# Gated expert biases: one fp16 pass over split parts in a 32 row tile, in place of an fp32 product

**Profile.** One profiled execution on the slowest core, in us unless ns is written; L12 is line 12 of the kernel. 1 busy time (PEld: TensorE's weight loads), 2 busy tenths in 40 slices (PEclk: granted clock), 3 DMA queues, 4 the chain that ended last, 5 costly groups with the idle time before them and its releaser, 6 DMA issues. The chain is left out here.

```text
span 2477.7 us, 49238 instructions
## 1 busy us (share of the span) xinstructions
PE 2182.4 (88%) x15501; PEld 1041.0 (42%) x15501; DVE 1836.3 (74%) x5634; ACT 1254.5 (51%) x2587; POOL 675.0 (27%) x700
## 2 busy tenths in 40 slices
PE   4456699949999994899999999999999985999998
PEld 4445547735555551233333333333333322555554
DVE  7799825548888874777777778778777745887886
ACT  2254415513333331577777777777777761333332
POOL 5443202213343331111111111111111101333433
PEclk8778899979999996899999999999999996999999
DMA  6000000030000000111111111111111101000000
GB/s 211 0 1 0 0 0 1 1 133 1 0 0 0 0 1 23 45 45 45 44 42 43 40 43 41 45 42 44 45 45 45 41 6 35 26 17 25 17 25 26
DMA packets 87016, 77.22 MB, mean 31 GB/s; under 512 B 32447, under 2 KB 77215, under 8 KB 86191
## 3 DMA queue, kind: packets, MB, share of 16 engines
q1 hardware_dynamic: 86838, 75.00, 10.2%
HBM read 49.21 MB, written 25.73 MB: 30 GB/s over the span
## 5 line engine op out<-in xcount | busy, mean ns | idle before, releaser
L1293 DVE CUSTOM_DVE_ANT_0 b_biased<-b_s_ps,b_bias_tab 128x512 bf16<-128x512 f32 x1024 | 666.1, 688 | 213.2 <-PE b_s_ps L1425 191.1
L1197 ACT ACTIVATE b_probsT<-b_t_ps,b_s_unscale 128x512 f32<-128x512 f32 x1024 | 645.9, 683 | 245.4 <-PE b_t_ps L1445 239.2
L1711 ACT ACTIVATE part_f<-experts__f,gscaled_f 128x256 f32<-128x256 f32 x512 | 214.6, 470 | 445.7 <-PE experts__f L1939 445.7
L1939 PE MATMUL experts__f<-w_hi_f,xT_hi_f 128*128 128x512 f16 x1024 | 390.7, 382 | 0.0
L1939 PE MATMUL experts__f<-w_lo_f,xT_hi_f 128*128 128x512 f16 x1024 | 390.6, 381 | 0.0
L1939 PE MATMUL experts__f<-w_hi_f,xT_lo_f 128*128 128x512 f16 x1024 | 390.1, 381 | 0.0
L1666 POOL TENSOR_TENSOR pair_f<-part_f 128x512 f32<-128x512 f32 x128 | 167.8, 1311 | 452.9 <-ACT part_f L1711 452.9
L1136 POOL TENSOR_TENSOR b_parts<-b_xn,b_zero 128x512 f16<-128x512 f32 x64 | 67.5, 1054 | 819.1 <-ACT b_xn L1181 661.1
L1462 PE MATMUL b_o_ps<-b_probsT,b_v_sb 128*32 128x512 f32 x2048 | 272.7, 604 | 16.0 <-DVE b_o_tok L1324 14.8
L1818 DVE SCALAR_TENSOR_TENSOR acc_f<-experts__f,gscaled_f,acc_f 128x256 f32<-128x256 f32 x384 | 185.8, 484 | 102.9 <-PE experts__f L1939 91.3
L1425 PE MATMUL b_s_ps<-b_k_stacks,b_q_stacks 48*128 48x512 f16 x1024 | 203.0, 393 | 32.7 <-DMA b_k_stacks<-b_probsT 21.7
(11 more groups left out here) (201 smaller groups left out, 3400.8 us busy)
## 6 DMA issues: line engine op xcount, KB each, us to landing
b_q_stacks<-b_q_parts SPq DMA_DIRECT2D x384, 32.0 KB, 1.8
b_k_stacks<-b_k_parts SPq DMA_DIRECT2D x384, 32.0 KB, 1.8
xres<-in_x_dram SPq DMA_DIRECT2D x16, 512.0 KB, 4.3
b_q_parts<-b_parts SPq DMA_DIRECT2D x32, 256.0 KB, 2.0
b_k_parts<-b_parts SPq DMA_DIRECT2D x32, 256.0 KB, 2.0
out_dram<-xres SPq DMA_DIRECT2D x16, 512.0 KB, 2.9
b_bias_tab<-b_ext SPq DMA_DIRECT2D x1, 4352.0 KB, 14.1
w_f<-in_few_dram SPq DMA_DIRECT2D x2, 2048.0 KB
```

The costliest lines, as they stand in the source:

```text
L1197: act.activation(probsT[:, kt, 2 * hp + e, :], bank(t_ps, e, t)[:, :], ACT.Exp, scale=s_unscale[:, 0:1]).then_inc(exp_done, 1)
L1293: dve.tensor_tensor_reduce(out=biased[:, t % 2, e, :], in0=bank(s_ps, e, t)[:, :], in1=bias_tab[:, window * S:(window + 1) * S], scale=1.0 ...
L1711: act.activation(part[:, j % 2, e - 4, :], main[n][:, h * D:(h + 1) * D], ACT.Copy, scale=gscaled[:, par, j, e:e + 1]).then_inc(scalar_fre ...
L1939: ins = pe.matmul(main[n][:, :], xs[:, par, j, k, :], ws[:, k, n * 512:(n + 1) * 512], start=(m == 0), stop=(m == 3 * KD - 1))
```

**Starting point.**

| what | value |
|---|---|
| time, median of 3 | 2478.38 us |
| profiled execution | 2479.51 us, span 2477.7 us |
| PE busy | 2182.4 us (88%) |
| DVE busy | 1836.3 us (74%) |
| ACT busy, POOL busy | 1254.5 us (51%), 675.0 us (27%) |
| L1939 expert matmuls, 3 x 1024 | 390.7 + 390.6 + 390.1 us busy |
| L1947 bias matmuls, 256 (two for each product) | 76.1 us busy, 379 ns each |
| L1925 gate transposes | 32 of 273 ns |
| L1818 VectorE weighted add from PSUM, 128x256 | 484 ns |
| L1823 VectorE bias add from PSUM, 128x256 | 421 ns |
| L1801 gates, L1804 scaled gates (560 to 900 us) | 710 ns, 242 ns each, 14 of each |
| preparation of the first expert layer | 516 to 560 us; GpSimd goes on at 554.76 us after 19.81 us of idle time put down to "issue" |

**Reference program.**

```python
B, S, D, O, E, K = (4, 512, 256, 256, 8, 2)
logits = jnp.einsum('bsd,ed->bse', x, gate_w) + gate_b
topv, topi = jax.lax.top_k(logits, K)
keep = jax.nn.one_hot(topi, E, dtype=jnp.float32).sum(axis=-2)
logits = jnp.where(keep > 0, logits, -jnp.inf)
gate_score = jax.nn.softmax(logits, axis=-1)
expert_out = jnp.einsum('bsd,edo->bseo', x, expert_w) + expert_b
out = jnp.einsum('bseo,bse->bso', expert_out, gate_score)
```

**Change tried.** The gates are split in an fp16 part and the rest, laid out for each tile of the group as 32 columns: high, low, high, zero (`gate_parts`). They are transposed by an fp16 matmul with an fp16 identity. The biases stand three times for each tile in 32 rows (`eb_rows`), are scaled by a power of two and split in fp16 parts: rows 0 to 15 hold the high part, rows 16 to 23 the low part (`eb_parts`). One fp16 matmul over the 32 rows of tile j, at the row position 32 j, then sums high x high, low x high and high x low, and VectorE removes the scale as it adds the result. The bias rows are loaded by 12 transfers in place of 4, and their largest magnitude is a third column of `wmax`.

```diff
         w_lo = sb("w_lo", [P, KD, E * D], F16)
         gw32 = sb("gw32", [P, KD, E])
         gw_hi = sb("gw_hi", [P, KD, E], F16)
+        eye = sb("eye", [P, P], F16)
         gw_lo = sb("gw_lo", [P, KD, E], F16)
         gate_b = sb("gate_b", [P, TG, E])
-        eb_rows = sb("eb_rows", [P, TG, D])
-        wmax = sb("wmax", [P, 2])
-        wmax_all = sb("wmax_all", [P, 2])
-        scale = sb("scale", [P, 2])
-        unscale = sb("unscale", [P, 2])
+        eb_rows = sb("eb_rows", [P, D])
+        eb_hi = sb("eb_hi", [P, D], F16)
+        eb_lo = sb("eb_lo", [P, D], F16)
+        eb_parts = sb("eb_parts", [P, D], F16)
+        is_lo = sb("is_lo", [P, 1])
+        is_hi = sb("is_hi", [P, 1])
+        wmax = sb("wmax", [P, 3])
+        wmax_all = sb("wmax_all", [P, 3])
+        scale = sb("scale", [P, 3])
+        unscale = sb("unscale", [P, 3])
         iota8 = sb("iota8", [P, TG, E])
         stats = sb("stats", [P, TG, 6])
         mv = sb("mv", [P, TG, 2])
...
         gz = sb("gz", [P, TG, E])
         gsum = sb("gsum", [P, TG])
         grec = sb("grec", [P, TG])
-        gates = sb("gates", [P, P])
+        gates = sb("gates", [P, TG, E])
+        gate_parts = sb("gate_parts", [P, TG, 4, E], F16)
         gscaled = sb("gscaled", [P, 2, TG, E])
-        gT = sb("gT", [P, P])
+        gT = sb("gT", [P, P], F16)
         acc = sb("acc", [P, TG, D])
         part = sb("part", [P, 2, 4, D])
         pair = sb("pair", [P, 2, 2, D])
...
                              .broadcast_to([P, TG, E])).then_inc(w_loaded, 16)
                 sp.wait_ge(zeroed, 1)
                 for j in range(TG):
-                    sp.dma_start(eb_rows[E * j:E * (j + 1), j, :], C.expert_b).then_inc(w_loaded, 16)
+                    for c in range(3):
+                        at = 32 * j + E * c
+                        sp.dma_start(eb_rows[at:at + E, :], C.expert_b).then_inc(w_loaded, 16)
                 if load_ahead is not None:
                     load_ahead(sp)
                 if out_dram is not None:
...
 
             @block.gpsimd
             def _(pool):
-                pool.memset(eb_rows[:, :, :], 0.0).then_inc(zeroed, 1)
-                pool.memset(gates[:, :], 0.0).then_inc(const_ready, 1)
+                pool.memset(eb_rows[:, :], 0.0).then_inc(zeroed, 1)
+                pool.memset(gate_parts[:, :, :, :], 0.0).then_inc(const_ready, 1)
+                pool.tensor_copy(eye[:, :], ident[:, :]).then_inc(const_ready, 1)
                 pool.memset(mhalf[:, :], -0.5).then_inc(const_ready, 1)
                 pool.iota(iota8[:, :, :], pattern=[[0, TG], [1, E]], base=0, channel_multiplier=0,
                           allow_small_or_imprecise_dtypes=True).then_inc(const_ready, 1)
...
                     dve.wait_ge(gate_mass, G * 3 + 3)
                     dve.reciprocal(grec[:, :], gsum[:, :]).then_inc(rec_ready, 1)
                     dve.wait_ge(rec_ready, G + 1)
-                    gv = gates[:, 0:TG * E].rearrange("p (t e) -> p t e", t=TG)
-                    dve.tensor_tensor(gv, gz[:, :, :], grec[:, :].unsqueeze(2).broadcast_to([P, TG, E]),
+                    dve.tensor_tensor(gates[:, :, :], gz[:, :, :], grec[:, :].unsqueeze(2).broadcast_to([P, TG, E]),
                                       ALU.mult).then_inc(gates_ready, 1)
                     dve.wait_ge(gates_ready, G * 2 + 1)
-                    dve.tensor_scalar(gscaled[:, par, :, :], gv, unscale[:, 0:1], None, ALU.mult).then_inc(gates_ready, 1)
+                    dve.tensor_scalar(gscaled[:, par, :, :], gates[:, :, :], unscale[:, 0:1], None, ALU.mult
+                                      ).then_inc(gates_ready, 1)
+                    need(dve, gT_done, G)
+                    dve.tensor_scalar(gate_parts[:, :, 0:3:2, :], gates[:, :, :].unsqueeze(2).broadcast_to([P, TG, 2, E]), 1.0,
+                                      None, ALU.mult).then_inc(parts_ready, 1)
+                    dve.wait_ge(parts_ready, G * 2 + 1)
+                    dve.tensor_tensor(gate_parts[:, :, 1, :], gates[:, :, :], gate_parts[:, :, 0, :],
+                                      ALU.subtract).then_inc(parts_ready, 1)
 
                 def combine(G, par, j):
                     T = G * TG + j
...
                                                  ALU.mult, ALU.add).then_inc(vector_free, 1)
                     dve.wait_ge(bias_done, T + 1)
                     dve.wait_ge(vector_free, T * 4 + 8)
-                    dve.tensor_tensor(acc[:, j, :], acc[:, j, :], bias_ps[:, 0:D], ALU.add).then_inc(acc_step, 1)
+                    dve.scalar_tensor_tensor(acc[:, j, :], bias_ps[:, 0:D], unscale[:, 2:3], acc[:, j, :], ALU.mult,
+                                             ALU.add).then_inc(acc_step, 1)
 
                 def finish(G, j):
 
...
                 row_stats(0)
                 layernorm(0)
 
-                dve.wait_ge(w_loaded, 16 * (3 + TG))
+                dve.wait_ge(w_loaded, 16 * (3 + 3 * TG))
                 dve.tensor_reduce(wmax[:, 0:1], w32[:, :, :, :], AX.XYZ, ALU.max,
                                   apply_absolute_value=True).then_inc(wmax_ready, 1)
                 dve.tensor_reduce(wmax[:, 1:2], gw32[:, :, :], AX.XY, ALU.max,
                                   apply_absolute_value=True).then_inc(wmax_ready, 1)
+                dve.tensor_reduce(wmax[:, 2:3], eb_rows[:, :], AX.X, ALU.max,
+                                  apply_absolute_value=True).then_inc(wmax_ready, 1)
+                dve.tensor_reduce(is_lo[:, :], ident[:, :].rearrange("p (j c e) -> p j c e", j=TG, c=4)[:, :, 2, :], AX.XY,
+                                  ALU.add).then_inc(eb_step, 1)
+                dve.wait_ge(eb_step, 1)
+                dve.tensor_scalar(is_hi[:, :], is_lo[:, :], -1.0, 1.0, ALU.mult, ALU.add).then_inc(eb_step, 1)
                 dve.wait_ge(wmax_all_ready, 1)
                 dve.tensor_scalar(wmax_all[:, :], wmax_all[:, :], 1e-30, 1e30, ALU.max, ALU.min).then_inc(prep_step, 1)
                 dve.wait_ge(prep_step, 1)
...
                                              w_hi[:, :, n * 512:(n + 1) * 512], ALU.mult, ALU.subtract).then_inc(w_ready, 1)
 
                 weights_lo(0)
+                dve.tensor_scalar(eb_hi[:, :], eb_rows[:, :], scale[:, 2:3], None, ALU.mult).then_inc(eb_step, 1)
+                dve.wait_ge(eb_step, 3)
+                dve.scalar_tensor_tensor(eb_lo[:, :], eb_rows[:, :], scale[:, 2:3], eb_hi[:, :], ALU.mult,
+                                         ALU.subtract).then_inc(eb_step, 1)
+                dve.wait_ge(eb_step, 4)
+                dve.tensor_scalar(eb_lo[:, :], eb_lo[:, :], is_lo[:, 0:1], None, ALU.mult).then_inc(eb_step, 1)
+                dve.wait_ge(eb_step, 5)
+                dve.scalar_tensor_tensor(eb_parts[:, :], eb_hi[:, :], is_hi[:, 0:1], eb_lo[:, :], ALU.mult,
+                                         ALU.add).then_inc(eb_step, 1)
                 gates_before_exp(0)
                 weights_lo(1)
                 gates_after_exp(0, 0)
...
                     ins.then_inc(logits_done, 1)
 
                 def turn_gates(G):
-                    pe.wait_ge(gates_ready, G * 2 + 1)
-                    pe.transpose(gT_ps, gates[:, :], ident[:, :]).then_inc(gT_done, 1)
+                    pe.wait_ge(parts_ready, G * 2 + 2)
+                    pe.matmul(gT_ps, gate_parts[:, :, :, :].rearrange("p t c e -> p (t c e)"), eye[:, :], start=True,
+                              stop=True).then_inc(gT_done, 1)
 
                 def experts(G, par, j):
                     T = G * TG + j
...
                             if j == 0:
                                 pe.wait_ge(gT_ready, G + 1)
                             pe.wait_ge(acc_step, T + 1)
-                            pe.matmul(bias_ps[:, 0:D], gT[:, :], eb_rows[:, j, :], start=True,
-                                      stop=True).then_inc(bias_done, 1)
+                            rows = slice(32 * j, 32 * (j + 1))
+                            pe.matmul(bias_ps[:, 0:D], gT[rows, :], eb_parts[rows, :], start=True, stop=True,
+                                      tile_position=(32 * j, 0)).then_inc(bias_done, 1)
 
                 turn(0)
                 pe.wait_ge(w_ready, 1)
                 gate_logits(0, 0)
-                pe.wait_ge(w_loaded, 16 * (3 + TG))
+                pe.wait_ge(eb_step, 6)
 
                 def group(G, par, left):
                     turn_gates(G)
```

More of the change, by code:

```diff
@@ L1597, in token_ffn @@
         logits_done = sem("logits_done")
+        eb_step = sem("eb_step")
+        parts_ready = sem("parts_ready")
         gate_step = sem("gate_step")
@@ L1669, in sum_parts @@
                     pool.tensor_tensor(rest[:, b, :], pair[:, b, 0, :], pair[:, b, 1, :], ALU.add).then_inc(rest_ready, 1)
-                pool.wait_ge(const_ready, 3)
+                pool.wait_ge(const_ready, 4)
                 rstd_of(0)
-                pool.wait_ge(wmax_ready, 2)
+                pool.wait_ge(wmax_ready, 3)
```

(4 more changed lines are left out.)

**Outcome.** The edit hardly moved the run time (-0.27%).

| | before | after |
|---|---|---|
| time, median of 8 runs | 2478.78 us (2475.83 to 2480.36) | 2472.43 us (2467.65 to 2476.55) |
| ratio after / before | | 0.9973, 95% interval 0.9962 to 0.9984 |
| profiled execution, span | 2477.7 us | 2474.5 us |
| PE, DVE, ACT, POOL busy | 2182.4, 1836.3, 1254.5, 675.0 us | 2171.9, 1873.5, 1254.7, 670.9 us |
| bias matmuls | 256 of 379 ns | 128 of 278 ns |

The kernel became 6.35 us faster, 0.26% by the medians. In the profiled executions the two expert layers together are 7.5 us shorter: the first takes 420.60 us from the issue of its weights' load to the start of its last residual add (before: 424.30; that add begins at 940.72 us, so the layer ends later than the 915 us given above), the second 422.79 us from that load to the end (before: 426.56).

A forecast was written before the change was run, and what follows sets the result against it. TensorE, always busy in the loop, was taken to set the pace; 14 us from the product and 2 us from the transposes, less about 2 us of preparation, led to 2465 us, range 2442 to 2484.

The forecast's parts named there:

- the shorter bias product: Expert layers' loop, 128 tiles: fp16 product in place of fp32 gains 0.11 us a tile, 14 us in all.
- the gate transposes: The 32 gate transposes, done in fp16, give some 2 us.
- the longer preparation: Ahead of each expert layer's loop: costs about 2 us, most of it hidden behind GpSimd's 19.81 us.
- the fp16 pass: Bias product on TensorE: one pass over 256 columns holds it 0.11 us; before, fp32 held it 0.43 us.
- two changes of tile form: Around each bias product: into 32 rows and back, 0.08 to 0.13 us each, 0.21 us a tile.
- the strongest way to slower: Bias product: each change costs a matmul's tail plus exposed weight load, 0.52 us a tile; kernel 2504 us.
- VectorE's added work: Loop: scaled bias add and two gate splits add under 1 us per four tiles, taken by VectorE's idle fifth.
- the 19.81 us: Preparation: time in which GpSimd is not yet ready, said to hide most of the longer preparation.

**Why the prediction was right or wrong.**

The forecast was 2465 us, a gain of 13.4 us; measured were 2472.43 us, a gain of 6.35. The direction was right and the time lies in the range of 2442 to 2484, but 7 us of the gain are missing. The forecast set 14 us for the shorter bias product and 2 us for the gate transposes against 2 us for the longer preparation of weights and biases ahead of each layer's loop. The first two came; the preparation was mis-sized, and the wait behind which it was to hide was misread.

**The main cause of the outcome.** In the loop of the two expert layers TensorE is busy all the time, so a product that holds it for 0.32 us in place of 0.43 us shortens each group of four tiles from 24.04 to 23.52 us, 16.6 us in all. The preparation ahead of each loop, for which TensorE waits, grew by 4.67 and 3.92 us and took 8.6 us of that back. With eight of the twelve bias loads left out (and with them the terms with a low part) and the split of the biases moved behind the second group's statistics, 7.4 us of the 8.6 came back and the kernel took 2466.18 us.

**Right: what the product costs.** The forecast took 0.11 us for the fp16 pass and 0.21 us for two changes of tile form, 0.08 to 0.13 us each. The lower end came from two distances in the position attention (0.31 less 0.23 us), where it is another pair of forms that changes; that the size carries over was an assumption, and it held. Measured: 0.10 us late into the 32-row product and 0.11 us late out of it, 0.32 us in all. Run over all 128 rows against a zero-padded table, the same pass held TensorE for 0.10 us and the kernel took 2449.21 us. So it is the form, not the data or the waits around the pass, that kept some 25 us of the gain away. The Trainium skill (TensorEngine Tiling (Array Packing), Key Properties) says that a change of the tiling mode drains TensorE; the trace agrees that the change costs time, 0.10 us into the form and 0.11 us out of it. Both are shorter than the tail of a matmul by the profile (0.38 less 0.22 us), whose ends are modelled, so no run here shows how much of the engine is drained.

**Right: the strongest way to slower did not come.** It set the whole tail of a matmul and an exposed weight load for each change, 0.52 us a tile, and gave 2504 us. Measured were 0.21 us: the weights are indeed no longer loaded ahead (the loader sits idle for 0.42 us before each 32-row load), but the tail does not come on top of the load. The 0.10 and 0.11 us are about as long as one weight load (0.09 and 0.10 us in the trace); whether they are that load or a part of the tail, the trace doesn't show.

**Right: the gate transposes and VectorE.** The transposes went from 0.11 to 0.06 us each, 1.6 us in all, where 2 were forecast. VectorE's added work was put at under 1 us to a group of four tiles; by its busy time from 600 to 900 us it was 1.1 us (243.34 us before, 262.97 after, in groups of 24.04 and 23.52 us). That it would fit into VectorE's idle time was right: TensorE has no idle time in that stretch.

**Wrong: the preparation, "about 2 us: most of it hides behind the 19.81 us in which GpSimd is not yet ready".** It cost 8.6 us. The 19.81 us, GpSimd's idle time after its reduction over partitions, were read as a time of GpSimd's own behind which new work costs nothing. They are not: GpSimd's next instruction needs the statistics that VectorE works out at the end of its preparation, and follows them by 6.9 to 8.0 us, in both layers of all six kernels. When the chain ahead grew, the idle time grew with it, to 21.68 us. With the split of the biases alone moved behind the statistics, it fell to 20.00 us and the layers became 2.7 us shorter. All that VectorE does between the landing of the loads and the statistics is therefore on the path: the split of the biases (1.64 us a layer), their reduction (0.3) and the split of the gates (0.4); the last two were read from the trace and not tried alone. The words "issue" in the profile, for a wait whose releaser it doesn't show, were taken for a delay of GpSimd's own.

**Missing: the loads.** The twelve loads of 8 KB, in place of four, were given no price of their own. They are issued in 4.65 us in place of 1.90, the first instruction of the preparation's chain waits for the last of them, and it began 2.47 us later in the first layer and 1.89 in the second. With four loads again the second group's normalisation came 1.3 and 1.4 us sooner and the kernel took 2470.42 us. Over all six kernels the chain begins 1.7 us later with twelve loads than with four, in both layers; what the first pair shows beyond that lies within the scatter of single executions (up to 0.8 us).

**What stays open.** What GpSimd does in the 6.9 to 8.0 us between the statistics and its next instruction stays unknown; no kernel here changed it. The Trainium skill (GPSIMD Engine Reference, Instruction dispatch) tells of a code load of some 6 us at the first call of a freshly loaded kernel, which no instruction in the profile shows; no run here tells whether it is that. The times alone do not show single terms of the preparation: with the split moved alone the kernel took 2471.72 us, 0.7 us less than the changed one, while its trace shows the layers 2.7 us shorter. Those terms therefore rest on the traces, one for each kernel; the two edits together are clear in the time as well, 6.25 us less than the changed kernel.

**What to carry to other kernels.**

A product that needs few rows need not be run in few rows: between matmuls of the full form, a zero-padded pass over all 128 rows held TensorE for 0.10 us, the 32-row form for 0.32. Before a preparation is called hidden behind an idle engine, ask what that engine waits for: measure how long after each candidate it goes on, in two places (both layers here) and in a kernel where the work between them differs, and take the candidate whose distance stays. Every load that the first instruction of a chain waits for is part of the chain, however small.

**What the runs showed of the hardware.**

- A change between the 128-row and the 32-row form cost 0.10 us into the 32-row form and 0.11 us out of it, and neither side's weights were loaded a matmul ahead (0.42 us of idle time at the loader before the 32-row load, at all 128 products).
- Twelve loads of 8 KB from one queue took 4.65 us to issue, 0.39 us each, behind a load of 2048 KB in the same queue. VectorE, waiting for the last of them, went on 10.2 to 11.0 us after the last issue with four loads and 9.4 to 9.9 us with twelve (first layer, three kernels each).
- After a reduction over partitions GpSimd took 6.9 to 8.0 us from the end of VectorE's statistics to its next instruction; ahead of that reduction, for the first group, it took 0.2 us (first layer, before and after), and for the third group at most 0.7 us (before, both layers).
